# Second block's 3x3 stage: where token transposes, the mask and subtraction, and the gate product sit

### Which function is being tuned?

```python
x = x + _L1_conv_ref(_gn(x), ...)        # _gn: group norm over 32 groups of 3 channels

z = (u @ W_in)[..., :192]                # gate branch
xBCdt = (u @ W_in)[..., 192:]            # 326 channels
xb = conv3x3_depthwise(xBCdt, conv_w)
xb = silu(xb + conv_b)
...
y = _ssd(xs, dt, A, Bs, Cs, 128) + xs * Ds   # four scan directions over tokens, reads xb by token
g = (y0 + y2 + wh1 + wh3) * silu(z)
g = g * rsqrt(mean(g * g) + 1e-5) * norm_w
return g @ W_out
```

### What does the change do?

The eight token transposes move from the slots (0,1) (0,2) (0,3) (1,1) (1,2) (1,3) (2,1) (2,2) to (0,1) (0,2) (0,3) (1,0) (1,1) (1,2) (1,3) (2,0), so that they lie in the first nine product slots. DVE's mask and subtraction for the next block are each cut into two halves; the mask's halves move from tile 0 to tile 1, those of the subtraction stand before and after the first `one` of tile 2. ACT's copy of the upper part moves from tile 1 to tile 2. The gate product of m = 4 is written to the two banks of the transposes and no longer to the zp banks, so that its wait is for the tokens' copies, not for the product of m = 3 to be read.

```diff
...
         turn_ps, turnz_ps = bank("turn"), bank("turnz")
+        gate_ps = {3: zp_ps, 4: [turn_ps, turnz_ps]}
         convk = ev[0][0:C].rearrange("c m s -> c (m s)")[:, 0:9 * CONV].rearrange("c (k n) -> c k n", k=9)
...
...
         WORK = [(n, m) for n in range(N) for m in range(5)]
-        AFTER = {(0, 1): 0, (0, 2): 1, (0, 3): 2, (1, 1): 3, (1, 2): 4, (1, 3): 5, (2, 1): 6, (2, 2): 7}
+        AFTER = {(0, 1): 0, (0, 2): 1, (0, 3): 2, (1, 0): 3, (1, 1): 4, (1, 2): 5, (1, 3): 6, (2, 0): 7}
         ORDER = (1, 2, 0, 3)
...
...
                 return (n, m - 1) if m else (n - 1, 2)
-            return (n, 3) if m == 4 else (n - 1, 4)
+            return (n - 1, m)
 
...
...
                             pe.wait_ge(summed, summed_by(pn, pm, 1))
-                    if k:
+                    if m == 3 and k:
                         pe.wait_ge(stat, STATS * (1 + sum(beside(i)[1] == 1 for i in range(n + 1))))
+                    if m == 4 and n:
+                        pe.wait_ge((tokx_ready, tokz_ready)[k], TURNS * n)
                     h = m - 3
                     for e, f in CUTS:
-                        last = pe.matmul(zp_ps[k][0:HALF, :], zide[e][:, h * HALF:(h + 1) * HALF], cut[f][n % 2][:, 1 + k, 1:1 + BROWS, :],
+                        last = pe.matmul(gate_ps[m][k][0:HALF, :], zide[e][:, h * HALF:(h + 1) * HALF], cut[f][n % 2][:, 1 + k, 1:1 + BROWS, :],
                                          start=((e, f) == CUTS[0]), stop=((e, f) == CUTS[-1]))
...
...
                         pe.wait_ge(hi_ready, n + 1)
-                        pe.wait_ge(lo_ready, n + 1)
+                        pe.wait_ge(lo_ready, 2 * n + 2)
                     if m < 3:
...
                             if k == 0 and nq == 1 and m == 0:
-                                pe.wait_ge(summed, summed_by(n - 1, 4, 1))
+                                pe.wait_ge(summed, summed_by(n - 1, 3, 1))
                                 mean(nb)
...
...
                 def upper(n):
-                    act.wait_ge(bits_ready, n + 1)
+                    act.wait_ge(bits_ready, 2 * n + 2)
                     if n >= 2:
...
...
                             act.wait_ge(summed, summed_by(n - 1, m, 1))
-                        act.activation(cz[u % 2][:], zp_ps[0][0:HALF, :], ACT.Copy).then_inc(taken, 1)
+                        act.activation(cz[u % 2][:], gate_ps[m][0][0:HALF, :], ACT.Copy).then_inc(taken, 1)
 
...
...
                         root(nb)
-                    if m == 1 and n + 1 < N:
+                    if m == 2 and n + 1 < N:
                         upper(n + 1)
...
...
                     if n >= 2:
-                        pool.wait_ge(lo_ready, n - 1)
+                        pool.wait_ge(lo_ready, 2 * (n - 1))
                     pair_inputs(pool, xn, n % NBIG, raw[n % 2]).then_inc(raw_ready, 1)
...
...
 
-                def lower_bits(n):
+                def lower_bits(n, i):
+                    v = slice(2 * i, 2 * i + 2)
                     dve.wait_ge(raw_ready, n + 1)
...
                         dve.wait_ge(hi_ready, n)
-                    dve.tensor_scalar(bits[:].bitcast(I32), raw[n % 2][:].bitcast(I32), UPPER, None, ALU.bitwise_and).then_inc(bits_ready, 1)
-
-                def lower(n):
-                    dve.wait_ge(bits_ready, n + 1)
+                    dve.tensor_scalar(bits[:, v].bitcast(I32), raw[n % 2][:, v].bitcast(I32), UPPER, None, ALU.bitwise_and).then_inc(bits_ready, 1)
+
+                def lower(n, i):
+                    v = slice(2 * i, 2 * i + 2)
+                    dve.wait_ge(bits_ready, 2 * n + i + 1)
                     if n >= 2:
                         dve.wait_ge(made, 16 * (n - 1))
-                    dve.tensor_tensor(cut[1][n % 2][:], raw[n % 2][:], bits[:], SUB).then_inc(lo_ready, 1)
+                    dve.tensor_tensor(cut[1][n % 2][:, v], raw[n % 2][:, v], bits[:, v], SUB).then_inc(lo_ready, 1)
 
...
...
                     dve.wait_ge(made, made_by(n, m, 2))
-                    v, c, z = halves(ev[n % 2][0:HALF, m, :]), image_of(cz[u % 2][:]), image_of(zp_ps[1][0:HALF, :])
+                    v, c, z = halves(ev[n % 2][0:HALF, m, :]), image_of(cz[u % 2][:]), image_of(gate_ps[m][1][0:HALF, :])
                     dve.tensor_tensor(v[:, 1], c, z, ADD)
...
...
                 invert(0)
-                lower_bits(0)
-                lower(0)
+                for i in range(2):
+                    lower_bits(0, i)
+                for i in range(2):
+                    lower(0, i)
                 for n, m in WORK:
...
...
                         continue
+                    if n and (m, 0) in AFTER:
+                        lay(n - 1, AFTER[(m, 0)])
                     both(n, m)
...
                         invert(nb)
-                    if m == 2 and n + 1 < N:
-                        lower(n + 1)
                     if n and (m, 1) in AFTER:
                         lay(n - 1, AFTER[(m, 1)])
+                    if m == 2 and n + 1 < N:
+                        lower(n + 1, 0)
                     one(n, m, 0)
...
                         lay(n - 1, AFTER[(m, 2)])
-                    if m == 0 and n + 1 < N:
-                        lower_bits(n + 1)
+                    if m == 1 and n + 1 < N:
+                        lower_bits(n + 1, 0)
+                    if m == 2 and n + 1 < N:
+                        lower(n + 1, 1)
                     one(n, m, 1)
...
                         lay(n - 1, AFTER[(m, 3)])
+                    if m == 1 and n + 1 < N:
+                        lower_bits(n + 1, 1)
                 for q in range(TURNS):
...
```

### Where does the old version spend its time?

How to read it: one execution, slowest core, us unless ns; L and a number is a source line. 1 busy time by engine, 2 the same in 40 slices (tenths; PEclk the granted TensorE clock), 3 DMA queues, 4 the chain that set the end, 5 groups by cost and what they waited for, 6 DMA issues and landing times. The chain is left out here.

```text
span 3628.8 us, 51322 instructions
## 1 busy us (share of the span) xinstructions
PE 2864.8 (79%) x17616; PEld 1713.9 (47%) x17616; DVE 2446.1 (67%) x3547; ACT 1206.6 (33%) x1909; POOL 735.5 (20%) x932
## 2 busy tenths in 40 slices
PE   5999858768769778838998994597589479569788
PEld 3555523323223222226666763454356355346578
DVE  5555478988989866645545454688577678677544
ACT  3444331131230327713343332033023113203498
POOL 2222000000000000021100100576432268352100
PEclk9999968868769789969899997898899789799765
DMA  3332231011010036621223225654554654454686
GB/s 80 107 99 81 75 57 47 12 35 46 12 35 20 3 91 179 167 57 63 76 71 92 71 78 136 171 110 100 148 119 105 166 138 109 117 147 100 171 257 176
DMA packets 375062, 355.87 MB, mean 98 GB/s; under 512 B 117884, under 2 KB 307192, under 8 KB 373400
## 3 DMA queue, kind: packets, MB, share of 16 engines
q1 hardware_dynamic: 333872, 327.73, 34.2%
q10 hardware_dynamic: 40960, 25.20, 2.9%
HBM read 216.19 MB, written 136.58 MB: 97 GB/s over the span
## 5 line engine op out<-in xcount | busy, mean ns | idle before, releaser
L1787 ACT ACTIVATE e_Pm<-e_eps 128x384 f32<-128x384 f32 x512 | 223.3, 489 | 751.9 <-PE e_eps L1709 720.1
L1155 PE MATMUL d_m<-d_cut,d_wide 96*128 96x512 f32 (+1 forms) x1728 | 454.7, 414 | 16.6 <-DVE d_cut L1335 16.6
L799 DVE SCALAR_TENSOR_TENSOR b_acc<-b_hp,b_wv,b_acc 128x1024 f32<-128x1024 f32 x336 | 402.8, 1278 | 0.0
L1155 PEld LDWEIGHTS d_m<-d_cut,d_wide 96*128 96x128 f32 (+1 forms) x1728 | 301.2, 180 | 111.0 <-issue 22.6
L1640 POOL TENSOR_TENSOR e_xw<-e_t,e_wst 128x384 f32<-128x384 f32 x252 | 235.0, 952 | 334.5 <-DMA e_t<-scr_tm 157.5
L686 PE MATMUL b_V<-b_hp,b_diag 128*128 128x512 f32 x480 | 232.3, 646 | 83.8 <-ACT b_hp L725 66.6
L264 PE MATMUL a_m<-a_cut,a_wide 96*96 96x512 f32 x1152 | 281.8, 397 | 15.3 <-DVE a_cut L448 15.3
L264 PEld LDWEIGHTS a_m<-a_cut,a_wide 96*96 96x96 f32 x1152 | 184.5, 162 | 104.1 <-issue 18.7
L1727 PE MATMUL e_inps<-e_H,e_ct 64*64 64x384 f32 x1024 | 224.3, 515 | 2.7 <-DVE e_H L1881 2.7
L1889 DVE TENSOR_TENSOR e_Wm<-e_Pm 128x384 f32<-128x384 f32 x256 | 160.3, 626 | 93.2 <-PE e_yps L1739 74.8
L1739 PE MATMUL e_yps<-e_t,e_Wm 64*64 64x32 f32 x6144 | 217.3, 218 | 4.0 <-DVE e_acc L1909 4.0
(11 more groups left out here) (239 smaller groups left out, 5178.2 us busy)
## 6 DMA issues: line engine op xcount, KB each, us to landing
e_t<-scr_tm SPq DMA_DIRECT2D x512, 128.0 KB, 3.0
scr_tm<-d_tok SPq DMA_DIRECT2D x32, 1036.0 KB, 4.4
e_t<-scr_tm SPq DMA_DIRECT2D x512, 48.0 KB, 2.3
scr_ys<-e_acc ACTq DMA_DIRECT2D x512, 48.0 KB, 2.2
f_y<-scr_ys SPq DMA_DIRECT2D x64, 384.0 KB, 4.2
scr_xs<-a_y SPq DMA_DIRECT2D x32, 384.0 KB, 3.0
scr_zs<-a_z SPq DMA_DIRECT2D x32, 384.0 KB, 3.5
b_xs<-scr_xs SPq DMA_DIRECT2D x12, 1024.0 KB, 12.2
```

What stands on the lines that cost most here:

```text
L799: own.up(dve.scalar_tensor_tensor(acc[c % 2][:], v, wv[:, col:col + 1], acc[c % 2][:], MUL, ADD))
L1155: last = pe.matmul(m_ps[v][0:cn, :], wide[e][:, dy, v, c0:c0 + cn], cut[f][n % 2][:, v, dy:dy + BROWS, :], start=(dy == 0 and (e, f) == CU ...
L1787: last = act.activation(Pm[n % 2][:, d, :], e_ps[d][:, 0:NH * W], ACT.Exp)
```

### How long did it take before?

| what | value |
|---|---|
| median of three runs | 3628.17 us (3623.3 to 3738.05) |
| the profiled execution | 3630.62 us, span 3628.8 us |
| PE busy | 2864.8 us (79%) |
| DVE busy | 2446.1 us (67%) |
| ACT busy | 1206.6 us (33%) |
| POOL busy | 735.5 us (20%) |
| PE busy, 1700 to 1800 us (stage d) | 91.74 of 100 us, granted clock 0.91 |
| DVE busy, same stretch | 49.76 of 100 us |
| ACT busy, same stretch | 37.52 of 100 us |

### What did the forecast say?

The prediction took PE to bound the stage. From 3628 us it took 37 us of waits (26 transposes, 7 second gate product, 4 token copies) and 7 us for the clock, giving 3584 us, range 3565 to 3604.

### What happened to the run time?

Change in run time: -1.7%.

With the change the kernel takes 3573.05 us (3561.18 to 3574.61) against 3631.91 us (3623.3 to 3738.05) for the kernel before: a ratio of 0.9834, with a 95% interval of 0.9804 to 0.9863. Medians and spreads in this document are of all executions, but its differences leave out a few executions that are some per cent slower at a lower clock, whatever the kernel (the 3738.05 us is one, and so are the traces with the old slots and with the slots and the upper part alone, of which only rows of the changed stage are used, which does not show it). So counted the kernel before takes 3628.17 us, and the change takes off 55.1 us. The profiled executions have spans of 3570.4 us after and 3628.8 us before, 58.4 us apart.

The account below looks back on a forecast made before the run.

Parts of the forecast that it names:

- PE bounds the stage: Stage from 1610 to 2210 us: PE busy about 544 of 600 us, so only waits and clock can move.
- the stall called issue: Transpose in slot (2,2) waits behind DVE's 2.55 us subtraction, 26.4 us over 14 blocks; 26 us taken off.
- The second gate product in other banks: End of each block: the second gate product no longer waits for the first to be read, 8.8 us; 7 taken off.
- three blocks give nothing back: Of 16 blocks, three gain nothing from the gate banks: the mean's product waits for DVE's statistics anyway, 10.3 us.
- moving ACT's 2.1 us copy of the upper part out of tile 1: PE's waits for ACT's token copy, 8.1 us, come partly from that copy in tile 1; 4 us taken off.
- The clock: PE's granted clock fell to 0.76, then 0.55 after long waits; fewer gaps, fewer falls, an estimated 5 to 10 us.
- The way named for a slower end: Denser PE work draws a mean clock of 0.86 instead of 0.94, adding 52 us: 3643 us; over 2% slower, chance 0.02.

### Why was the prediction right, and which of its terms were off?

The main cause is the order of two operations on DVE in tile 2. The copy that empties the transposes' bank stood behind a subtraction of 2.55 us for the next block, and PE waited for it, 1.83 us in eleven blocks and 2.10 us in three, in all 26.4 us. This is the copy, in the kernel before; the subtraction had started at 2127.00 us:

```profile
2129.47 0.48 DVE L1373 COPY d_tok<-d_turn 128x326 f32<-128x326 f32 x1
```

With those two statements swapped in the kernel before, and nothing else, it took 3590.4 us in place of 3627.7. In the traces the 15 block periods (each from a block's first gate product to the next block's) fall by 36.0 us in sum, where the full change takes off 57.4 of their 564.1 us.

Step by step:

- That PE bounds the stage, and that the stall called issue is DVE's subtraction ahead of a copy, held. The prediction took off 26 us, and gave the credit to the earlier slots and to the halves of the subtraction, neither of which is needed. At full clock the price is a little higher: an ordinary block with the stall takes 34.57 us and one without it 32.57, so 2.00 us for a listed wait of 1.83, an estimated 28 us in fourteen blocks.
- The second gate product in other banks was put at 7 us. It was worth more: a listed gap of 0.52 us costs 0.99 us (3.76 against 2.77 us for the stretch). With that part alone undone the 15 periods grow by 10.4 us and the medians differ by 16.3 us (3589.4 against 3573.1). That three blocks give nothing back, those in which PE waits for the next image's statistics, was right: that wait grew from 3.4 to 4.4 us each.
- That moving ACT's 2.1 us copy of the upper part out of tile 1 would save 4 us of the waits for ACT's token copy did not come true: they rose from 8.1 to 9.2 us. Of the 8.1 us, 3.6 are seven gaps of 0.51 us between the last block's transposes, at the end of the stage, which this move does not touch. The other 4.5 are one wait of 1.5 us in each of the three blocks with statistics, and there the prediction had the cause right. The copy of the upper part stood just ahead of the token copy, behind a function table and a square root (rows of ACT before; PE's transpose starts at 1821.87):

```profile
1819.41 2.11 ACT L1217 ACTIVATE d_cut<-d_bits 96x2304 fp32r<-96x2304 f32 x1
1821.42 0.31 ACT L1246 ACTIVATE d_tok<-d_turnz 128x192 f32<-128x192 f32 x1
```

  With the old slots and the rest of the change these waits in tile 1 are gone, and one of 0.87 us stands in tile 2, where the moved copy is now ahead of a token copy. What the prediction left out is the effect of the new slots. They put a transpose earlier into tile 1; its token copy queues behind the function table (1.28 us) and the wait for DVE's number, and the wait is 2.05 us. These are ACT's rows of such a block after the change:

```profile
1802.52 1.28 ACT L1207 ACT_TABLE_LOAD   x1
1805.05 0.20 ACT L1207 ACTIVATE d_small<-d_small 96x1 f32<-96x1 f32 x1 [1.25 <-DVE d_small L1320]
1805.15 0.31 ACT L1249 ACTIVATE d_tok<-d_turnz 128x192 f32<-128x192 f32 x1
```

  With the old slots and the rest of the change the 15 periods were 7.1 us shorter than with the new ones (499.6 against 506.7), 6.8 of it in these three blocks, though the times of the two do not differ beyond their intervals (3570.98 and 3573.05 us). The new slots are thus no part of the gain once the order on DVE is right and the gates have banks of their own.
- The clock was put at 5 to 10 us and was mis-sized; it is about 14 us in the ordinary blocks, the eleven in which no statistics are waited for and a next input is prepared. Before the change they are in sum 15.6 us above eleven times 34.57 us, of which some 2 us are two further gaps for ACT. With only the second gate product moved to banks of its own they are 15.5 us above the full-clock sum, with no gap in front of a gate product left. After the change they are all at 31.6 us. With the order of the two statements alone put right, eight of the eleven are at full clock and two still hold a fall. Neither the gap of 0.52 us in front of the second gate product nor a stall of 0.63 us in place of the long one brought a fall; a gap of 1.12 us for ACT did, in two blocks of three.
- The way named for a slower end, a lower clock for denser work, did not come: PE was busy in all of 195 us from 1955 to 2150 us at a granted clock of 1.00. (Its price was worked out on 560 us of work; the trace has 544.)

The forecast of 3584 us lies 11 us above the measured 3573.05 us. It took off 44 us, where the 15 periods lost 57.4: the clock and the gap in front of the second gate product were sized too small, by more than the 4 us that the token copies were to give and did not, so the errors cancelled in part. In the eleven ordinary blocks the sum closes: 22.0 us for the long stall, 10.9 for the other gap and 15.6 above full-clock time make 48.5, and 48.2 are measured. The 8.2 us that the three blocks with statistics lost are not taken apart by any run. The two halves of the subtraction and of the mask, which looked like a part of the cure, are none: with both whole and only the slots and the upper part moved the kernel took 3582.3 us, 46.3 us below before, and its ordinary block of 32.6 us equals that of the kernel after with the second gate product put back into the shared banks.

What stays open is which of the long stalls brings a fall. Before the change the same 1.83 us stall stood three times in a row, once in each block from 2066 to 2170 us, at a granted clock of 1.00 (window: length, busy of PE, PEld, DVE, ACT, POOL, granted clock, DMA):

```profile
2066.00:2170.00 104.00, 96.71 (x480) 71.38 (x480) 52.84 (x79) 37.81 (x58) 4.54 (x4) 1.00 0.23 76
```

### What carries over to other kernels?

When a busy engine waits for a short copy and the profile names no one, look at what the copying engine does just before: an operation for the next block, long and not urgent, ahead of a copy that frees a bank, can cost the busy engine most of its length in every block (here 2.00 us of 2.55). Swap the two before dividing the operation or moving the work of the other engine. Price a gap by the difference of two block periods and not by its listed idle time, since here 0.52 us cost 0.99 and 1.83 cost 2.00, and expect a long gap to cost clock as well (here about 14 us for eleven gaps of 1.83 us).

### What did the runs show of the hardware?

- DVE works through its queue in order: the 0.48 us copy, whose transpose was done, started (at 2129.47 us) only when the 2.55 us subtraction in front of it (from 2127.00 us) had ended, and two statements swapped were worth 37.3 us. The Trainium skill, "TensorE: Matmul & The Clock Gate", section "Architectural detail", says the same of ACT's and DVE's queues.
- The granted clock fell behind stalls of PE of 1.83 us (0.76, then 0.55 in windows of 5 us) and behind a pair of gaps of 1.12 and 0.38 us (0.50 for the next 5 us, with 18 matmuls in 6.69 us in place of 4.36), in some blocks and not in others, while gaps of 0.52 and 0.63 us brought none. After the change it still falls behind the waits for the statistics of 4.4 us, to 0.50 in this window (columns as above), and that is part of why these three blocks take 42.0 to 43.1 us where the others take 31.6:

```profile
1788.00:1793.00 5.00, 4.38 (x12) 3.43 (x13) 0.44 (x2) 0.00 (x0) 0.00 (x0) 0.50 0.00 0
```

  The Trainium skill, "TensorE: Matmul & The Clock Gate", section "What's actually happening", says that the default state is the throttled one and that activity releases it. These traces agree: the clock went down after idle time and came back while PE was busy (0.60, 0.72, 1.00 in three windows of 5 us with only the second gate product moved), and 195 us of unbroken work did not lower it.
- Cutting DVE's operations in two costs 0.15 us of DVE each in the running stage (0.75 us for half a mask against 1.35 for the whole, 1.35 us for half a subtraction against 2.55) and nothing of a block, which takes 32.6 us with whole operations and with halves. It costs more at the start of the stage, where POOL prepares the next input at the same time. There the mask took 2.30 us whole and 3.33 us as two halves, the subtraction 3.40 us whole and 4.53 us as two halves (timeline of the kernel after):

```profile
1606.02 3.33 DVE L1333 TENSOR_SCALAR d_bits<-d_raw 96x1152 int32<-96x1152 int32 x2 [8.59 <-POOL d_raw L131]
1607.07 1.67 POOL L129 TENSOR_TENSOR d_raw<-d_xn 96x576 f32<-96x576 f32 x1
...
1609.28 4.53 DVE L1340 TENSOR_TENSOR d_cut<-d_raw,d_bits 96x1152 fp32r<-96x1152 f32 x2
```

  PE's first product waited 18.7 us in place of 16.6, the one effect of the halves on PE that these traces show. Each instruction of DVE lost about as much again, whole or half: 2.30 - 1.35 = 0.95 us for one mask, 3.33 - 1.50 = 1.83 us for two halves. The Trainium skill, "SBUF — State Buffer", section "Who interferes with whom", says that a DVE instruction with two inputs in SBUF contends with a GpSimd instruction that reads SBUF, that a tensor_scalar can contend too, and that the shared pair of ports is an exclusive lock. The loss in this trace, about as much by the instruction whatever its length, would fit such a lock; which operation held the pair, it does not show.
